# Side steps dealt to the places of an attention phase by weight instead of by number

## The chip, the cores and the metric

One core of a Trainium2 chip runs the whole program. The time is the device time of one execution in microseconds; the median of three runs is given. TensorE (PE) does the matrix products, ScalarE (ACT) the exponentials and evictions, VectorE (DVE) reductions and elementwise work, GpSimd (POOL) and SyncE (SP) here mostly issue DMAs.

## What is computed

Four sequences of 256 tokens (128 channels) pass through two layers. Each layer is a gated attention followed by a gated feed-forward part with experts:

```
x = x + tanh(g_xattn[0]) * xattn0(layernorm(x), ctx)   # causal self attention + cross attention, 16 heads of 8
x = x + tanh(g_ffn[0])   * ffn0(layernorm(x))          # 8 experts of 128 -> 256 -> 128, silu, grouped top 2
x = x + tanh(g_xattn[1]) * xattn1(layernorm(x), ctx)   # cross attention only
x = x + tanh(g_ffn[1])   * ffn1(layernorm(x))          # 8 experts of 128 -> 64 -> 128, gelu, top 2, and a shared one
```

The context has 1601 rows of 64 channels per sequence. All tokens go through all experts and are weighted afterwards, so the work doesn't depend on the routing.

## The kernel before

**Phases.** A phase is the attention of one sequence in one layer; there are eight (`PHASES = 2 * B`, F = 0 to 7). Two sequences run as lanes: phases 0, 1 are layer 0 of sequences 0, 1; phases 2, 3 their layer 1; phases 4 to 7 the same for sequences 2, 3. A phase of layer 0 has self attention (4 cycles, in two groups of heads) and cross attention (26 cycles), one of layer 1 the 26 cycles alone.

**Cycles, units, places.** A cycle works on 128 keys and eight heads. It has two units. On TensorE the first unit is the score products of the cycle (line 1321), the second the value products of the cycle before (line 1354); on ScalarE the first is the exponential of three of four score banks (line 753, the wide one), the second that of the fourth bank. So a phase has 60 units (layer 0) or 52 (layer 1), 448 in all, and line 753 runs 448 times: the n-th exponential tells the place in a trace. The scores of the next cycle wait for the wide exponential of this one.

**Side steps.** Everything else is cut into side steps: the layer norms (`ln_attn`, `ln_ffn`), the transposes (`xT_attn`, `xT_ffn`, `ctxT`), the projections of the next phase's queries, keys and values (`qk_self`, `q_cross`, `keys`, `values`, `v_self`), the split of queries and keys in a high and a low part (`self_split`, `key_split`), the bound on the scores with its check (`bound`, `count`, `shift`), the output projection of the phase before (`yT`, `project`) and the experts (`gate`, `up`, `expert`, or `hidden`, `gelu`, `gateT`, `gated`, `expert1`). In a phase they serve the next attention phase and the feed-forward part of the phase before. `idle` steps issue nothing. The order is written by hand in lists: `SECOND` for phase 0 (with thirteen `turn` steps that transpose the expert weights, and `FIRST_REST` before them), `MIDDLE` for phases 1, 2, 5, 6 (the eight experts of layer 0), `RESTART` for 3 and 4, `FINISH` for 7.

**Places.** `side_slots(F)` gives each step a place, which is the unit behind which it is issued. All engines walk through the same order (`phase_slots`): at each unit its own part of the unit, then its part of the steps of that place. Each engine's queue is in order, so TensorE issues scores, the products of the even place's steps, value products, the products of the odd place's steps, the next scores. The last seven places (`TAIL`) of a phase stay empty, so that what was split last can be placed before the next phase.

**Banks.** The products of most side steps go to one of two spare PSUM banks in turn (`SPARE_PLACE`, by the steps' order). A product waits until the step two before it has been read out of its bank (`spare_take`), by ScalarE or VectorE. A full bank is 128 x 512 values; `gate`, `up`, `expert`, `turn`, `values`, `hidden`, `gated`, `expert1` and the larger `ctxT` and `keys` are such. A gate goes TensorE, ScalarE (tanh, line 820), VectorE (line 1233); an up then VectorE (line 1239); the expert's product needs the up's result, and VectorE sums it (lines 1108, 1110). The router (`router0`) reads `xT` as VectorE copied it from the bank (line 1166). VectorE's key reductions are lines 928 and 930.

**Transfers.** SP places the split keys and queries and the shift rows in the operands of the next phase (lines 535, 539, 638, 646) by DMA, one after another; for a phase of layer 0 the keys of the cross attention stand ahead of the shift rows of the self attention.

Of the kernel before, what the change touches and what calls it, by code (L numbers as in the profile page):

```python
# [191 lines left out]
          ("gateT", 0)] + EXPERTS1)  # L192


UNPLACED = ("key_split", "softmax", "gelu", "setup")
TAIL = 7


def side_steps(F):
    if F in (PROLOGUE, 0):  # L200
        return SECOND if F == 0 else FIRST + FIRST_REST
    if F >= PHASES - 1:
        return FINISH if F < EPILOGUE else AT_END
    return MIDDLE if layer_of(F - 1) == 0 else RESTART


def side_slots(F):

    n = UNITS_OF[F]
    slots = [[] for _ in range(n)]  # L210
    first, steps = 0, side_steps(F)
    if F == 0:
        first = SELF_UNITS - 1
        for i, step in enumerate(FIRST_REST):
            slots[i * first // len(FIRST_REST)].append((PROLOGUE, step))
    places = sum(kind not in UNPLACED for kind, _ in steps)
    room = n - first - (TAIL if F < PHASES - 1 else 0)
    at = 0
    for step in steps:
        slots[first + min(at, places - 1) * room // places].append((F, step))  # L220
        at += step[0] not in UNPLACED
    return slots


# [32 lines left out]
def flamingo(nc, x, ctx_512, g_xattn, g_ffn, Wk, bk, Wq, bq, Wv, bv, Wck, bck, Wcq, bcq, Wcv, bcv, Wp, bp,  # L257
             gate_w, w13, w2, W1q, b1q, W1k, b1k, W1v, b1v, W1o, b1o,
             gate1, Wf1, bf1, Wf2, bf2, Ws1, bs1, Ws2, bs2, route_scale, out):
    with ExitStack() as ctx:  # L260
# [460 lines left out]
        def phase_slots():  # L721

            for step in FIRST:
                yield None, PROLOGUE, step
            for F in range(PHASES):
                for n, steps in enumerate(side_slots(F)):
                    yield FIRST_UNIT[F] + n, F, None
                    for counted, step in steps:
                        yield None, counted, step

            for u in range(2 * len(CYCLES), 2 * len(CYCLES) + 2 * LAG):
                yield u, EPILOGUE, None
            for step in side_steps(EPILOGUE):
                yield None, EPILOGUE, step
# [881 lines left out]
```

## Time and profile before

| what | value |
|---|---|
| median of three runs | 676.82 us (675.86 to 677.89) |
| the profiled execution | 677.07 us, of which the profile's span is 675.0 us |
| TensorE products / weight loads | 551.9 us (82%) / 312.8 us (46%) |
| ScalarE | 505.4 us (75%) |
| VectorE | 337.4 us (50%) |
| GpSimd | 11.6 us (2%) |
| mean granted TensorE clock | 0.965 |
| phases 0 to 7, from first wide exponential to the next phase's | 84.4, 82.7, 76.4, 72.3, 81.9, 82.5, 76.4, 61.4 us (the last to the end of its exponentials) |

The span runs from the first to the last instruction. Before phase 0 lie 31.2 us of loading and first projections, behind phase 7 about 25.8 us for the last feed-forward part. "Busy" is the time in which an engine executes; waits are not in it. Matmuls are pipelined and overlap a little, so the sums of TensorE are not free of overlap. In a row of the timeline the bracket at the end says how long the engine stood idle before the instruction, and what ended that.

### The profile page before, as it was taken

To read this page: it belongs to the slowest core of one execution; us is meant where nothing else is said; L and a number is where in the kernel's file an instruction comes from. 1 tells how busy PE (TensorE), PEld (TensorE's weight loads), DVE (VectorE), ACT (ScalarE), POOL (GpSimd) and SP (SyncE) were. 2 spreads that over 40 slices of the span, in tenths; PEclk is the share of its full clock that TensorE was granted. 3 is DMA by queue.
4 is the path that set the end of the run, shared out by engine and by line. 5 is a ranking of instruction groups with operands and counts; after the bars stand their busy time and mean duration, and the time that the engine had idled before them with its cause. 6 is when DMAs were issued, how large, how long until landed. Compare 5 with 4: busy or idle time off the path is not lost. (4 is left out here: it accounts for less than half of the span.)

```text
span 675.0 us, 24054 instructions
## 1 busy us (share of the span) xinstructions
PE 551.9 (82%) x10635; PEld 312.8 (46%) x10635; DVE 337.4 (50%) x1034; ACT 505.4 (75%) x613; POOL 11.6 (2%) x32
## 2 busy tenths in 40 slices
PE   3669898889988898797887978889988899778755
PEld 2447453555535454344443445455544455334333
DVE  6561471585615855356535582267533675203243
ACT  2359899866898559898786987885699756999832
POOL 3000000000000000000000000000000000000000
PEclk9599999999999999999998989999999999999788
DMA  5374114004020041120401004000410012100000
GB/s 166 105 258 137 55 47 152 3 2 148 16 54 2 2 149 35 26 87 2 150 21 55 33 2 157 6 2 2 149 36 2 3 74 76 34 2 2 2 9 13
DMA packets 30192, 38.45 MB, mean 57 GB/s; under 512 B 10408, under 2 KB 26374, under 8 KB 30086
## 3 DMA queue, kind: packets, MB, share of 16 engines
q1 hardware_dynamic: 29510, 35.30, 15.9%
q8 instruction: 86, 1.41, 0.9%
q0 software_dynamic: 576, 1.57, 0.7%
q14 instruction: 20, 0.16, 0.1%
HBM read 6.77 MB, written 0.52 MB: 11 GB/s over the span
## 5 line engine op out<-in xcount | busy, mean ns | idle before, releaser
L753 ACT ACTIVATE probs<-score_ps 128x1536 f32<-128x1536 f32 (+1 forms) x448 | 432.1, 1010 | 97.9 <-PE score_ps L1321 80.3
L1354 PE MATMUL acc<-probs,vo 128*9 128x256 f32 (+1 forms) x3328 | 222.6, 384 | 9.1 <-ACT probs L753 3.7
L1321 PE MATMUL score_ps<-qo,ko 32*128 32x256 f32 (+1 forms) x1664 | 106.4, 330 | 47.9 <-ACT probs L753 43.7
L1354 PEld LDWEIGHTS acc<-probs,vo 128*9 128x9 f32 (+1 forms) x3328 | 80.5, 91 | 84.9 <-ACT probs L753 20.3
L1321 PEld LDWEIGHTS score_ps<-qo,ko 32*128 32x128 f32 (+1 forms) x1664 | 62.6, 182 | 121.4 <-ACT probs L753 92.3
L1418 PE MATMUL spare<-xT,w13T 128*32 128x256 f32 x1024 | 67.9, 383 | 10.5 <-DVE hidT L1233 5.5
L1026 DVE STREAM_TRANSPOSE turned<-acc 128x512 f32<-128x512 f32 x24 | 17.2, 717 | 89.9 <-PE acc L1354 85.3
L1418 PEld LDWEIGHTS spare<-xT,w13T 128*32 128x32 f32 x1024 | 29.0, 109 | 37.0 <-DVE hidT L1233 13.1
L1418 PE MATMUL spare<-w2T,hidT 128*32 128x128 f32 x1024 | 34.2, 274 | 3.4 <-DVE hidT L1239 3.4
L820 ACT ACTIVATE qp_self<-spare 128x512 f32<-128x512 f32 x32 | 19.0, 595 | 21.2 <-PE spare L1418 20.7
L1233 DVE SCALAR_TENSOR_TENSOR hidT<-qp_self,spare 128x512 f32<-128x512 f32 x32 | 22.0, 687 | 23.5 <-ACT qp_self L820 22.3
L1418 PEld LDWEIGHTS spare<-w2T,hidT 128*32 128x32 f32 x1024 | 27.7, 110 | 10.1 <-DVE hidT L1239 5.7
L1418 PE MATMUL spare<-w_cv,cxT 128*32 128x128 f32 (+1 forms) x816 | 30.9, 289 | 1.6 <-ACT vo L803 1.6
L1239 DVE SCALAR_TENSOR_TENSOR hidT<-hidT,spare 128x512 f32<-128x512 f32 x32 | 22.0, 688 | 20.2 <-PE spare L1418 19.5
L1418 PEld LDWEIGHTS spare<-w_cv,cxT 128*32 128x32 f32 (+1 forms) x816 | 24.6, 116 | 7.3 <-ACT vo L803 1.8
L793 ACT ACTIVATE kf<-spare,qk_b 128x512 f32<-128x512 f32 (+1 forms) x32 | 18.7, 602 | 8.3 <-PE spare L1506 8.2
L1506 PE MATMUL spare<-cxT,w_ck 128*128 128x512 f32 (+1 forms) x64 | 20.7, 423 | 2.6 <-DVE w_ck L1139 2.0
L1180 DVE TENSOR_TENSOR cxT<-spare,cxT 64x512 fp32r<-64x512 f32 (+2 forms) x20 | 9.8, 489 | 24.4 <-ACT cxT L783 23.8
L1418 PE MATMUL spare<-ident,xn 128*32 128x128 f32 x256 | 11.0, 293 | 12.4 <-DVE xn L898 10.4
L803 ACT ACTIVATE vo<-spare 128x512 f32<-128x512 f32 (+1 forms) x32 | 16.7, 521 | 4.2 <-PE spare L1418 4.0
L1110 DVE SCALAR_TENSOR_TENSOR y<-spare,combine,y 128x128 f32<-128x128 f32 x56 | 17.0, 345 | 4.9 <-PE spare L1418 4.8
L1222 DVE SCALAR_TENSOR_TENSOR xs<-spare,gates,xs 128x256 f32<-128x256 f32 x8 | 3.9, 484 | 27.5 <-PE spare L1418 27.5
(191 smaller groups left out, 529.8 us busy)
## 6 DMA issues: line engine op xcount, KB each, us to landing
ko<-kp_cross SPq DMA_DIRECT2D x26, 800.5 KB, 5.8
raw<-in_L_ffn_w_weight SPq DMA_DIRECT2D x12, 256.0 KB, 3.1
qo<-qp_cross SPq DMA_DIRECT2D x24, 128.0 KB, 2.1
cx<-in_ctx SPq DMA_DIRECT2D x4, 384.0 KB
qo_self<-qp_self SPq DMA_DIRECT2D x12, 128.0 KB, 2.3
ko_self<-kp_self POOLq DMA_DIRECT2D x12, 128.0 KB, 2.5
qo<-zeros SPq DMA_DIRECT2D x8, 128.0 KB, 2.2
xs<-in_x SPq DMA_DIRECT2D x4, 128.0 KB, 2.6
```

Of the source, the lines that this page charges most:

```text
L753: act.activation(dst, src, ACT.Exp, scale=SCALE).then_inc(probs_ready, 1)
L793: spare_free(act.activation(kf[:, c0:c1], ps[:, 0:c1 - c0], ACT.Identity, bias=qk_b[:, bias:bias + 1]), use)
L803: spare_free(act.activation(v_cross[lane][0:rows, k0:k0 + n, :, 0:D], ps[0:rows, 0:n * C].rearrange("p (t h d) -> p t h d", t=n, h=H), ACT ...
L820: act.activation(gate_tanh, ps[:], ACT.Tanh, scale=0.5).then_inc(tanh_ready, 1)
L1026: dve.transpose(turned[:].rearrange("p n b w -> p (n b w)"), acc[:]).then_inc(acc_read, 1)
L1110: ins = dve.scalar_tensor_tensor(ffn[lane][:, t, :], src, combine[:, t, e:e + 1], ffn[lane][:, t, :], ALU.mult, ALU.add)
L1233: spare_free(dve.scalar_tensor_tensor(hidT[:, i % 2, :, :].rearrange("p c t -> p (c t)"), gate_tanh, 1.0, ps[:], ALU.add, ALU.mult), use)
L1239: spare_free(dve.scalar_tensor_tensor(hid, hid, 0.5, ps[:], ALU.mult, ALU.mult), use)
L1321: mm = pe.matmul(score_ps[0:keys, at:at + nq], k_op[rows, PAIR * g + n, kt * P:kt * P + keys], q_op[rows, PAIR * g + n, q0:T], start=(n == ...
L1354: mm = pe.matmul(acc[32 * i:32 * i + D + 1, T * n + q0:T * n + T], v_op[0:keys, kt, h, :], probs[0:keys, k % PROBS, at:at + nq], start=(kt ...
L1418: mm = pe.matmul(out[c:d], w[:, c:d], x, start=start, stop=stop, skip_group_check=True)
L1506: mm = pe.matmul(ps[:, 0:c1 - c0], ck_w[layer_of(F + 1)][:, n, :], cxT[lane][:, c0:c1], start=(n == 0), stop=(n == 1))
```

## The change

```diff
-UNPLACED = ("key_split", "softmax", "gelu", "setup")
+WEIGHT = {"key_split": 0, "softmax": 0, "gelu": 0, "setup": 0, "idle": 4, "ln_attn": 5, "ln_ffn": 5, "yT": 2, "self_split": 4,
+          "xT_attn": 5, "xT_ffn": 5, "v_self": 5, "q_cross": 5, "project": 5, "router0": 3, "bound": 5, "count": 3,
+          "shift": 3, "gateT": 4}
+FULL = 10
 TAIL = 7
...
-    places = sum(kind not in UNPLACED for kind, _ in steps)
+    total = sum(WEIGHT.get(kind, FULL) for kind, _ in steps)
     room = n - first - (TAIL if F < PHASES - 1 else 0)
     at = 0
     for step in steps:
-        slots[first + min(at, places - 1) * room // places].append((F, step))
-        at += step[0] not in UNPLACED
+        slots[first + min(at * room // total, room - 1)].append((F, step))
+        at += WEIGHT.get(step[0], FULL)
     return slots
```

Before, the steps of a phase are spread by their number: the k-th counted step gets place `k * room // places`. After, the running sum of weights takes the number's place; kinds that the table doesn't name weigh 10. In phase 1, room is 53, for 55 counted steps before and a total weight of 418 after; in phase 2 it is 45 for the same steps; in phase 0, 46 places from place 7 on for 43 steps and a weight of 322; in phases 3 and 4, 45 and 53 for 39 and 273; in phase 7, 52 for 25 and 145. A full bank then takes 1.27 places in phase 1 and 1.08 in phase 2, an idle step half of one. The places by the two formulas, as kind and number before>after:

```
phases 1, 5: keys0 0>0 keys1 0>1 keys2 2>3 yT 5>5 project 7>6 ln_ffn0 8>6 keys3 9>7 ln_ffn1 10>8 values0 11>9 ln_ffn2 12>10
 xT_ffn 13>11 router0 14>11 gate0 15>12 up0 16>13 gate1 17>14 softmax2,expert0 18>15 up1 19>17 key_split0,gate2 20>18 expert1 21>19
 up2 22>21 key_split1,gate3 23>22 expert2 24>23 up3 25>24 key_split2,gate4 26>26 expert3 26>27 up4 27>28 key_split3,gate5 28>29
 expert4 29>31 up5 30>32 gate6 31>33 expert5 32>34 up6 33>36 gate7 34>37 expert6 35>38 up7 36>40 expert7 37>41 ln_attn0 38>42
 values1 39>43 ln_attn1 40>44 values2 41>45 ln_attn2 42>46 xT_attn 43>47 q_cross 44>47 values3 45>48 bound 47>50 count 49>51 shift 52>52
phases 2, 6: keys0 0>0 keys1 0>1 keys2 2>2 yT 4>4 project 6>5 ln_ffn0 7>5 keys3 8>6 ln_ffn1,values0 9>7 ln_ffn2 10>8 xT_ffn 11>9
 router0 12>10 gate0 13>10 up0 13>11 gate1 14>12 softmax2,expert0 15>13 up1 16>14 key_split0,gate2 17>15 expert1 18>16 up2 18>17
 key_split1,gate3 19>18 expert2 20>20 up3 21>21 key_split2,gate4 22>22 expert3 22>23 up4 23>24 key_split3,gate5 24>25 expert4 25>26
 up5 26>27 gate6 27>28 expert5 27>29 up6 28>30 gate7 29>31 expert6 30>32 up7 31>34 expert7 31>35 ln_attn0 32>36 values1 33>36
 ln_attn1 34>37 values2 35>38 ln_attn2 36>39 xT_attn 36>39 q_cross 37>40 values3 38>41 bound 40>42 count 41>43 shift 44>44
phase 0: turn1 9>9 turn4 13>14 turn8 18>20 ctxT0 19>22 turn11 23>26 ctxT1 24>27 turn12 25>29 xT_attn 26>30 qk_self 27>31 keys0 28>32
 keys3 34>38 v_self 35>40 q_cross 36>40 bound(self) 38>41 values0 39>42 key_split0 40>43 key_split1 42>46 key_split3 45>49
 bound(cross) 46>49 count 48>51 shift 51>52
phases 3, 4: ctxT0 1>0, 1>0 ctxT1 3>3, 4>3 ln_attn2 4>4, 5>5 xT_attn 5>5, 6>6 bound 24>22, 28>26 xT_ffn 25>22, 29>26
 hidden0 26>23, 31>27 hidden2 28>27, 33>31 gelu 30>28, 35>33 shift 42>42, 50>50
phase 7: yT 16>11 project 18>12 ln_ffn2 24>17 xT_ffn 29>20 hidden0 31>22 hidden1 33>26 hidden2 35>29 gelu 37>33 gateT 41>36
 gated0 43>37 gated1 45>41 expert1 47>44 and 49>48
```

## Rows read from the trace of the kernel before

**Rows 1.** The page, part 1: busy time and share of the span by engine.

```profile
PE 551.9 (82%) x10635; PEld 312.8 (46%) x10635; DVE 337.4 (50%) x1034; ACT 505.4 (75%) x613; POOL 11.6 (2%) x32
```

**Rows 2.** The chain of waits in phase 7: start, us, what.

```profile
593.95 1.45 ACT probs L753
595.40 0.04 issue
595.45 0.56 PE score_ps L1321 x7
```

**Rows 3.** Windows, phases 1, 2, 5, 6: length, PE, PEld, DVE, ACT, POOL busy, clock, DMA, GB/s.

```profile
115.57:198.22 82.65, 73.46 (x1471) 41.97 (x1468) 45.07 (x134) 63.85 (x77) 0.00 (x0) 1.00 0.14 45
198.22:274.63 76.41, 67.52 (x1326) 37.91 (x1330) 43.69 (x134) 57.86 (x70) 0.00 (x0) 1.00 0.12 42
428.87:511.38 82.51, 73.78 (x1471) 42.03 (x1468) 45.07 (x134) 63.85 (x77) 0.00 (x0) 1.00 0.11 39
511.38:587.78 76.40, 67.57 (x1326) 37.92 (x1330) 42.46 (x127) 57.86 (x70) 0.00 (x0) 1.00 0.12 42
```

**Rows 4.** Windows of two, two, four and one cycles with 0, 1, 2, 3 banks.

```profile
266.38:270.49 4.11, 3.07 (x52) 1.39 (x56) 0.86 (x6) 3.88 (x5) 0.00 (x0) 1.00 0.03 10
...
618.53:623.15 4.62, 4.62 (x84) 2.39 (x88) 1.29 (x4) 3.88 (x5) 0.00 (x0) 1.00 0.01 4
...
158.16:170.80 12.64, 12.64 (x276) 7.79 (x279) 7.09 (x12) 9.21 (x11) 0.00 (x0) 1.00 0.55 197
...
240.38:244.41 4.03, 3.99 (x88) 2.47 (x85) 2.66 (x6) 2.53 (x3) 0.00 (x0) 1.00 0.97 355
```

**Rows 5.** Windows: expert stretches of phases 2, 1, and one cycle of each.

```profile
212.55:253.09 40.54, 36.50 (x772) 21.52 (x773) 27.67 (x68) 23.70 (x30) 0.00 (x0) 1.00 0.18 63
135.24:174.85 39.61, 36.59 (x764) 21.62 (x760) 27.57 (x67) 24.95 (x31) 0.00 (x0) 1.00 0.19 65
...
141.95:146.53 4.58, 3.29 (x76) 2.14 (x80) 4.34 (x9) 2.54 (x4) 0.00 (x0) 1.00 0.01 2
219.34:224.03 4.69, 3.63 (x67) 1.84 (x70) 4.33 (x14) 2.44 (x4) 0.00 (x0) 1.00 0.02 3
```

**Rows 6.** Waits of PE in 212.55:253.09 (phase 2): us in total, times, longest.

```profile
PE spare L1418 <- DVE hidT L1233: 2.1, 5, 0.7
PE spare L1418 <- DVE hidT L1239: 0.9, 1, 0.9
PE spare L1418 <- DVE y L1108: 0.9, 1, 0.9
```

**Rows 7.** Waits of PE in 135.24:174.85 (phase 1).

```profile
PE spare L1418 <- DVE y L1108: 1.3, 1, 1.3
PE spare L1418 <- DVE hidT L1239: 0.9, 2, 0.7
PE spare L1418 <- DVE hidT L1233: 0.7, 1, 0.7
```

**Rows 8.** Timeline of DVE, phases 1 and 2: start, us, instruction, idle before.

```profile
132.01 0.42 DVE L1166 COPY xT<-spare 128x256 f32<-128x256 f32 x1 [1.28 <-PE spare L1418]
...
222.97 1.81 DVE L928 TENSOR_REDUCE k_range<-kf 128x1 f32<-128x1601 f32 x1
224.82 0.69 DVE L1233 SCALAR_TENSOR_TENSOR hidT<-qp_self,spare 128x512 f32<-128x512 f32 x1
```

**Rows 9.** Timeline of PE, phases 3 and 4, the transposes of the normalized rows.

```profile
283.09 0.65 PE L1418 MATMUL spare<-ident,xn 128*32 128x128 f32 x16 [2.31 <-DVE xn L898]
...
358.00 0.64 PE L1418 MATMUL spare<-ident,xn 128*32 128x128 f32 x16 [3.61 <-DVE xn L898]
```

**Rows 10.** Timeline of SP near the end of phase 0.

```profile
101.00 2.57 SPq L539 DMA_DIRECT2D ko<-kp_cross  x3
105.50 2.14 SPq L646 DMA_DIRECT2D qo_self<-shift_parts  x2
```

**Rows 11.** Windows: the last 5 us of phase 0.

```profile
109.50:114.50 5.00, 3.46 (x56) 1.18 (x48) 0.00 (x0) 4.83 (x6) 0.00 (x0) 1.00 0.04 12
```

**Rows 12.** Windows: a stretch behind the gelu of phase 7.

```profile
631.90:638.70 6.80, 5.96 (x62) 2.63 (x66) 0.41 (x1) 5.15 (x6) 0.00 (x0) 0.50 0.00 0
```

## The prediction

> **What bounds the kernel now.** I read the page's busy shares first: TensorE 82%, ScalarE 75%, VectorE 50% of the span [rows 1]. An average says little here, so I went to the chain of waits. In the last phase it only alternates between scores on TensorE (0.56 us) and the wide exponential on ScalarE (1.45 us) [rows 2]: with no side work a cycle of two places costs their sum and a handover of 0.04 us, and TensorE's other work, the value products, fits beside the exponential. Then the windows by phase: in phases 1, 2, 5 and 6, which carry the eight experts of layer 0, TensorE is busy 73.5 of 82.7 us and 67.5 of 76.4 us, ScalarE only 63.9 and 57.9 [rows 3]. There TensorE is the likelier bound, and its idle time, 8.7 to 9.2 us a phase, is the most that a rearrangement can win.
>
> The price of a cycle comes from windows that begin and end on a wide exponential, so that whole cycles lie in them [rows 4]: no side bank 4.11/2 = 2.05 us, one full bank 4.62/2 = 2.31, two 12.64/4 = 3.16, three 4.03. The second and third bank cost 0.85 and 0.87 us each, the first only 0.26, because it fills the time that TensorE spends waiting for the exponential. So a bank moved from a cycle that has two or three into a cycle that has none saves 0.86 - 0.26 = 0.60 us. That is what a better dealing can earn, and it can earn it only once per cycle that lies at the floor.
>
> By the Trainium skill (Perfetto Trace Analysis, Identifying the Most-Contended Engine) matmul busy time is a poor measure of how close TensorE is to its limit, and the share of weight loads is to be read instead. In the four two-bank cycles those loads take 7.79 of 12.64 us; by that rule TensorE has room there, no bank would cost the full 0.86 us and the sum below would shrink towards nothing. The even steps of 0.85 and 0.87 us per bank [rows 4] speak for a limit on TensorE, so I take these.
>
> **The change, part by part.** Nothing is computed differently: the steps, their order and with it the spare banks' order stay; only the place of each step moves. A step issues all that belongs to it on every engine, so its DMAs move with it.
>
> *Evening out.* I counted banks per cycle from the two formulas. Phase 1, places 12 to 47: of the cycles at the floor before (12, 42, 44, 46) only 46 stays; eleven cycles with two or three banks become nine with two, and eight have one. Phase 2, places 6 to 41: five cycles without a full bank (6, 10, 36, 38, 40) become two (8, 40), and no cycle has three banks where four did. Three cycles less at the floor give 3 x 0.60 = 1.8 us a phase; phases 5 and 6 repeat 1 and 2 within 0.2 us [rows 3], so 7.2 us. In phase 0 the thirteen weight turns are spread, five floor cycles become three: 1.2 us. Phases 3 and 4 hardly move (most steps by 0 to 3 places), phase 7 lies at the floor throughout: 0. Sum **8.4 us**.
>
> *Waits set free.* In the expert stretch four three-bank and six two-bank cycles of phase 2 took 40.54 us where the prices give 4 x 4.03 + 6 x 3.16 = 35.1; in phase 1 39.61 against 35.6 [rows 5]. Part of the excess is named: TensorE waits for VectorE 3.9 us there in phase 2 [rows 6] and 2.9 us in phase 1 [rows 7]. The waits come where VectorE has a long job in its queue, as the 1.81 us reduction over the keys that stands ahead of a gate's product [rows 8], and two full-bank steps of the same place or of neighbouring ones follow at once. With 1.08 places (phase 2) or 1.27 (phase 1) per full bank a score or value product lies between two banks more often. The wait behind the first expert's sum (0.9 us) stays in phase 2, where softmax, gate, expert and up keep their spacing, with some 0.5 us of the others: 2.5 of 3.9 goes. In phase 1 there is one place more after it; I keep 1.1, and 1.8 goes. Four phases: **8.6 us**, bounds none and all 13.6. Phases 3 and 4: TensorE waits 2.31 and 3.61 us for the normalized rows [rows 9], behind the context transposes, of which at least one moves a place forward in each phase. I take 0.5 us each, **1.0 us** (0 to 2).
>
> *New waits.* In phases 1 and 5 the router comes into the place of the transpose it reads, without a product between them: VectorE's copy of 0.42 us [rows 8] lies open, 0.5 us. TensorE runs in order, so the next product and the exponential behind it wait too. The layer norm comes nearer the transpose that reads it; I allow the size of that copy again, 0.4 us in each of the four phases. In phases 3 and 4 the bound and the transpose share a place and the first hidden product follows: 0.5 us each. Together 2 x 0.9 + 2 x 0.4 + 1.0 = **3.6 us**, from 0 to twice that. Bound, count and shift draw together before phases 1, 2, 3, 6 and 7, but scores or values lie between each pair; I cost that at nothing. If this cover is gone it is about one such copy each, some 2.5 us in all, inside the upper end.
>
> *The transfers of phase 0.* The split of the keys follows the first bound on VectorE, now at place 41 instead of 38, and the three key transfers follow the split: they were issued from 101.00 us [rows 10], the self shift stands behind them on SP's queue, and after them 5 us of quiet are left before phase 1's first scores, with a DMA share of 0.04 [rows 11]. I count some four of these gone: three places at 2.05/2 us and the products of the place in which the bound now stands. What could be late next is the shift for the self attention; I take **0.5 us** (0 to 3). In the other phases the keys are split at most one place later and long before their use; POOL's transfers of the self keys have more distance still.
>
> *Phase 7.* Its steps come up to nine places earlier, but all cycles cost 2.05 or 2.31 either way, and after the last place everything waits for the last value product as before. Around the gelu stands a stretch with TensorE granted 0.50 of its clock, which is the 1.2 GHz level [rows 12]; if one comes or goes elsewhere it is worth up to some 3 us, half such a stretch, in either direction. I take 0.
>
> **Sum:** -8.4 - 8.6 - 1.0 + 3.6 + 0.5 = -13.9 us on the profiled execution's own 677.07 us (span 675.0): 663.2. Its median of three runs is 676.82, 0.04% away, which I leave out. **Predicted: 663.2 us.**
>
> **Rivals.** *Evening only.* The waits travel with the expert steps, since each bank still needs ScalarE, VectorE and a free bank: -8.4 + 3.6 + 0.5 = -4.3, 672.8 us. For it: the order of steps and the two banks are unchanged. Against: several waits fall in the places that held two or three full banks.
>
> *Slower: VectorE's queue in the two-bank cycles.* Key splits and softmax weigh 0, so they get no place and fall wherever the sum stands, mostly in cycles that are to be full now. Two cycles of today show the price: two banks with such jobs took 4.58 and 4.69 us [rows 5], 1.47 more than 3.16. Five such jobs in each of four phases: 20 x 1.47 = 29.4 us, in place of the excess of today, 2 x (5.4 + 4.0) = 18.8; with evening and new waits -8.4 - 18.8 + 4.1 + 29.4 = +6.3, 683.4 us. It decides from 23.1/20 = 1.15 us per job. Against: the last split of the keys falls into the first of the four cycles that took 3.16 us on average [rows 4], and nothing shows of it. By the Trainium skill (TensorE: Matmul & The Clock Gate, Architectural detail: the array is 16× 32×32, not 1× 128×128) VectorE's queue is strictly first in, first out; the trace agrees: the product at 224.82 us starts only behind the reduction from 222.97 [rows 8].
>
> *Nothing to even out.* If a cycle's length comes from the round through ScalarE, VectorE and a free bank, and not from TensorE, banks cost the same wherever they stand, and the new waits lie in TensorE's spare time: 677 us. That is what the weight-load rule of that page would make of it. Against it stand four two-bank cycles in which TensorE is busy 12.64 of 12.64 us [rows 4]. A change that didn't move the steps would give the same, but the formulas do move 43 to 56 of them in five phases.
>
> **How the numbers follow.** Forecast 0.55, evening only 0.29, nothing to even out 0.07, VectorE's queue 0.09. The first two are faster by over 0.3% (2 us, about what a measurement of this kernel can tell from no change): 0.84 faster, 0.07 the same, 0.09 slower. The range takes in both: downwards all 13.6 us of waits gone and no new ones (-5.0 and -4.1 more: 654), with a clock stretch less 652; upwards 672.8 of the second case and a little of its upper bound, 674. It leaves out the last two cases and little else.
>
> **What would show it.** Right: phases 1, 2, 5 and 6 shorter by 2 to 5 us each, no cycle over 4.2 us in their expert stretches, four or five fewer cycles at 2.05 us in each pair of them, TensorE's waits for VectorE there below 2 us a phase; phase 0 shorter by about 1 us; phases 3, 4 and 7 within 2 us. Wrong: expert cycles of two banks at 3.6 us or more on average, waits for the gate's product above 3 us a phase, or scores at the start of phase 1 that wait for a transfer.

## The result, and the profile after

The changed kernel takes 673.55 us (median of 17 runs, 667.15 to 678.37) where the kernel before takes 677.40 (17 runs beside them). The ratio, which leaves out the one slow run at 678.37 us, is 0.9933, with a 95% interval of 0.9917 to 0.9949: faster by 0.5 to 0.8%, a third of the 2.0% that was forecast, and at the upper edge of the range (652 to 674 us). The profiled execution took 673.36 us (span 671.3) against 677.07 (675.0), so the two traces differ by 3.7 us where the sum said 13.9.

The page's busy times hardly move [rows 1] (TensorE 556.1 us, ScalarE 505.1, VectorE 338.2): the same work, with other idle time between it.

The windows by phase of the changed kernel, phases 1 to 7 (columns as in [rows 3]):

```profile
115.14:196.95 81.81, 73.36 (x1471) 42.05 (x1468) 45.23 (x134) 64.05 (x78) 0.00 (x0) 1.00 0.14 46
196.95:270.23 73.28, 67.30 (x1326) 37.72 (x1330) 43.83 (x134) 57.75 (x70) 0.00 (x0) 1.00 0.13 44
270.23:342.78 72.55, 58.36 (x1103) 32.08 (x1104) 38.59 (x121) 59.69 (x72) 1.63 (x3) 0.98 0.20 66
342.78:426.79 84.01, 68.00 (x1245) 37.64 (x1234) 40.01 (x121) 65.77 (x79) 1.63 (x3) 0.94 0.15 51
426.79:508.60 81.81, 73.35 (x1471) 42.04 (x1467) 45.24 (x134) 64.06 (x77) 0.00 (x0) 1.00 0.11 39
508.60:581.85 73.25, 67.30 (x1326) 37.71 (x1330) 42.59 (x127) 57.74 (x69) 0.00 (x0) 1.00 0.13 44
581.85:644.43 62.58, 49.35 (x846) 24.22 (x839) 15.44 (x53) 54.43 (x57) 0.00 (x0) 0.92 0.01 4
```

Against the kernel before, phases 1 and 5 are 0.8 and 0.7 us shorter, 2 and 6 both 3.1, together 7.8. Phase 0 is 0.4 us shorter (83.99). Phase 3 is 0.3 us longer, phase 4 2.1, phase 7 and what lies behind it 2.2. These make the 3.7.

**Where the gain came.** The expert stretch, the places in which the eight experts run, did nearly what was forecast. First the kernel before, places 12 to 41 of phase 1 and 10 to 35 of phase 2, cut at wide exponentials; then the same places of the changed kernel:

```profile
130.63:179.52 48.89, 45.62 (x972) 27.20 (x968) 32.43 (x90) 33.98 (x42) 0.00 (x0) 1.00 0.15 53
210.50:257.76 47.26, 42.85 (x923) 25.62 (x915) 32.21 (x89) 30.30 (x39) 0.00 (x0) 1.00 0.16 55
```

```profile
132.04:176.28 44.24, 42.63 (x876) 25.06 (x878) 27.75 (x67) 33.20 (x39) 0.00 (x0) 1.00 0.17 59
209.62:250.92 41.30, 40.37 (x844) 23.64 (x848) 27.88 (x69) 29.23 (x36) 0.00 (x0) 1.00 0.18 63
```

The stretch is 4.7 and 6.0 us shorter. Not all of that is won: some 2.5 to 3 us of TensorE's work has left these places for others. What counts is the idle time of TensorE, length less busy time: 3.27 to 1.61 us and 4.41 to 0.93. TensorE's waits for VectorE fell from 2.9 to 1.6 us and from 3.9 to 0.9. Those before are [rows 6, 7], to which the wider windows used here add none; those in the same two windows of the changed kernel are (phase 1, then phase 2; us in total, times, longest):

```profile
PE spare L1421 <- DVE hidT L1236: 1.1, 1, 1.1
PE spare L1421 <- DVE y L1111: 0.5, 1, 0.5
...
PE spare L1421 <- DVE y L1111: 0.7, 1, 0.7
PE spare L1421 <- DVE xT L1169: 0.2, 1, 0.2
```

**Where it was given back.** Idle time of the whole phase, less that of the stretch, gives what lies outside: 5.92 to 6.84 us in phase 1, 4.48 to 5.05 in phase 2. TensorE's waits in the whole of phase 1, in the kernel before and then in the changed one, tell what grew:

```profile
PE score_ps L1321 <- ACT probs L753: 4.9, 10, 1.0
...
PE acc L1354 <- issue: 0.7, 1, 0.7
...
PE score_ps L1324 <- ACT probs L756: 3.0, 5, 1.0
PE spare L1421 <- DVE xT L1169: 1.2, 2, 0.6
PE acc L1357 <- issue: 1.1, 1, 1.1
...
PE spare L1421 <- DVE xn L901: 0.5, 1, 0.5
```

The wait for the wide exponential shrank, because side work now fills it. New are the waits for the normalized rows (`xn`) and their transposed copy (`xT`), and a longer one for TensorE's own sequencer ("issue"). Added up outside the stretch over phases 1, 2, 5 and 6, the wait for the exponential is 5.9 us shorter; the waits for `xn` and `xT` bring 5.7 us where there were none, the sequencer's ahead of value products 1.8 more, and the rest, balanced, 1.2: together 8.6.

Two patterns stand behind these. The first is steps of neighbouring places that now share one. TensorE and VectorE in the cycle of place 10 of phase 1 (3.08 us before, 3.81 now):

```profile
129.99 0.65 PE L1421 MATMUL spare<-ident,xn 128*32 128x128 f32 x16 [0.46 <-DVE xn L901]
130.76 0.42 DVE L1169 COPY xT<-spare 128x256 f32<-128x256 f32 x1 [0.83 <-PE spare L1421]
131.25 0.31 PE L1421 MATMUL spare<-router_w,xT 128*32 128x8 f32 x16 [0.61 <-DVE xT L1169]
131.49 0.51 PE L1324 MATMUL score_ps<-qo,ko 32*128 32x256 f32 x8
```

The transpose waits 0.46 us for the layer norm, and the router behind it 0.61 for VectorE's copy of the transposed rows; the scores, and so the exponential, come behind both. Place 46 (2.06 to 3.03) shows the same, with the query's product in the router's place: it waits 0.6 us for that copy. In place 38 of phase 2 (2.05 to 3.48) the transpose waits 0.52 us for the layer norm. The second pattern is the shift, now one place behind the count whose flag it reads; place 52 of phase 1:

```profile
187.70 0.15 DVE L978 TENSOR_SCALAR flag<-spare 1x1 int32<-1x1 f32 x1 [0.28 <-PE spare L1532]
...
189.22 0.28 DVE L910 CAST shift_parts<-qf_cross 16x256 fp32r<-16x256 f32 x1 [1.37 <-DVEq L990]
...
189.22 1.05 PE L1357 MATMUL acc<-probs,vo 128*9 128x256 f32 x16 [1.12 <-issue]
```

Flag, value load and branch follow each other without cover, and the value product waits for TensorE's own sequencer. In the kernel before the flag was old when it was read: the same product stood 0.69 us there, and the one in phase 2, which stands 0.97 in the changed kernel, 0.57:

```profile
266.91 1.05 PE L1354 MATMUL acc<-probs,vo 128*9 128x256 f32 x16 [0.57 <-issue]
```

**Phases 3 and 4** show a third one. The first context transpose moved from place 1 to place 0. The changed kernel's VectorE and TensorE in the second cycle of phase 3 and at the transpose of the normalized rows behind it, then the same in phase 4:

```profile
272.89 1.41 DVE L1183 TENSOR_TENSOR cxT<-spare,cxT 64x512 fp32r<-64x512 f32 x2 [8.20 <-ACT cxT L786]
274.33 0.72 DVE L1029 STREAM_TRANSPOSE turned<-acc 128x512 f32<-128x512 f32 x1
275.31 1.05 PE L1357 MATMUL acc<-probs,vo 128*9 128x256 f32 x16 [2.81 <-ACT probs L756]
280.47 1.08 PE L1421 MATMUL spare<-ident,xn 128*32 128x128 f32 x16 [2.16 <-DVE xn L901]
...
345.45 1.41 DVE L1183 TENSOR_TENSOR cxT<-spare,cxT 64x512 fp32r<-64x512 f32 x2 [6.96 <-ACT cxT L786]
346.88 0.72 DVE L1029 STREAM_TRANSPOSE turned<-acc 128x512 f32<-128x512 f32 x1
347.70 1.14 PE L1357 MATMUL acc<-probs,vo_self 128*9 128x256 f32 x16 [2.20 <-DVE turned L1029]
355.00 0.79 PE L1421 MATMUL spare<-ident,xn 128*32 128x128 f32 x16 [1.08 <-DVE xn L901]
```

The context's subtraction (L1183) waits for ScalarE's copy, and the reading of the finished accumulator (L1029) stands behind it on VectorE. Until that is done the next value product, which starts the accumulator anew, can't go: 2.81 us and 2.20 us, the first put down to the exponential because that ended last by the record. The cycles grow from 2.72 to 4.56 and from 1.86 to 5.60 us (some of the last in a stretch at half the clock). Every run shows it: with the transpose in place 0 (the changed kernel, e2, e5, e6 and e7 below) these cycles take 4.4 to 6.0 us, with it in place 1 (the nine others) 2.72 in phase 3 and 1.9 to 2.0 in phase 4. The wait for the normalized rows did shorten, as forecast, from 2.31 to 2.16 and from 3.61 to 1.08 us [rows 9].

### The profile page after: what moved, and what is told of

Read it like the earlier page. It is cut to its first block and busy times, and to the rows that moved or that the text cites. A ratio compares the mean times of both kernels' runs of the same rounds, so it can differ in the third digit from the quotient of the medians.

```text
span 671.3 us, 24053 instructions
## 1 busy us (share of the span) xinstructions
PE 556.1 (83%) x10635; PEld 314.9 (47%) x10635; DVE 338.2 (50%) x1034; ACT 505.1 (75%) x613; POOL 11.6 (2%) x32
## 5 line engine op out<-in xcount | busy, mean ns | idle before, releaser
L1029 DVE STREAM_TRANSPOSE turned<-acc 128x512 f32<-128x512 f32 x24 | 17.2, 717 | 63.4 <-PE acc L1357 63.2
L1183 DVE TENSOR_TENSOR cxT<-spare,cxT 64x512 fp32r<-64x512 f32 (+2 forms) x20 | 9.8, 489 | 41.3 <-ACT cxT L786 40.6
L1357 PE MATMUL acc<-probs,vo_self 128*9 128x256 f32 (+1 forms) x256 | 15.0, 357 | 2.2 <-DVE turned L1029 2.2
```

Of the source, the lines that this page charges most:

```text
L1029: dve.transpose(turned[:].rearrange("p n b w -> p (n b w)"), acc[:]).then_inc(acc_read, 1)
L1357: mm = pe.matmul(acc[32 * i:32 * i + D + 1, T * n + q0:T * n + T], v_op[0:keys, kt, h, :], probs[0:keys, k % PROBS, at:at + nq], start=(kt ...
```

## Experiments

Each ratio is to the kernel before, with its 95% interval; each phase length is from the run's own profile. The diffs are against the changed kernel where nothing else is said.

**e1: the weights in phases 1, 2, 5 and 6 alone. e2: in phases 0, 3, 4 and 7 alone.** In the other phases each counted step weighs 1, as before.

```diff
+    by_weight = F in (1, 2, 5, 6)          # e2: (0, 3, 4, 7)
+    weigh = lambda kind: WEIGHT.get(kind, FULL) if by_weight else int(kind not in UNPLACED)
...
-        at += WEIGHT.get(step[0], FULL)
+        at += weigh(step[0])
```

> Weights in phases 1, 2, 5 and 6 alone; phases 0, 3, 4 and 7 deal by number as before. Theory (the gain of the expert stretches is real, and the other phases give part of it back): phases 1 and 5 shorter than before by 0.7 to 0.9 us, 2 and 6 by 3.1, the rest as before, so 7 to 8 us under the kernel before, a ratio of about 0.989. Rival (the granted clock, 0.953 after against 0.965 before, took the gain, wherever the steps stand): the clock stays near 0.953 and the ratio near the 0.993 of the whole change.

> Weights in phases 0, 3, 4 and 7 alone, the expert phases by number. Theory: phases 3 and 4 longer by 0.3 and 2.1 us, phase 7 by about 1, phase 0 shorter by 0.4: 2 to 4 us over the kernel before, a ratio of about 1.005. Rival (clock): whatever the clock gives, between 0.995 and 1.01, with no one place that explains it.

Measured: e1 0.9882 (0.9855 to 0.9910), e2 1.0058 (1.0034 to 1.0083). In e1 the four phases have the lengths of the changed kernel (81.74, 73.25, 81.99, 73.26 us), and as the granted clock is 1.00 there in e1, in the changed kernel and in the one before, it has no part in their gain. In e2 phases 2, 5 and 6 have those of before (76.41, 82.52, 76.41; phase 1, with a stretch at half the clock in it, 84.22), phases 3 and 4 together are 1.0 us longer (2.4 were expected), phase 7 and what lies behind it 2.2. So the gain lies in the expert phases, and dealing out the rest by weight gives about half a per cent of the time back.

**e3: the context transposes of phases 3 and 4 back behind the first cycle.**

```diff
+        if step == ("ctxT", 0) and F in (3, 4):
+            place = max(place, 1)
```

> The changed kernel with one step moved back: the first context transpose of phases 3 and 4 at place 1 instead of 0, so that VectorE reads the accumulator of the phase before ahead of it. Theory: the waits of 2.8 and 2.2 us ahead of the second value product of phases 3 and 4 go, and with them 1.8 us in the second cycle of phase 3 and 3.7 in that of phase 4, so 4 to 5.5 us under the changed kernel, a ratio of about 0.986 to the kernel before; the granted clock rises by some thousandths, as two half-clock stretches lie there. Rival (clock): the wait goes, but other half-clock stretches take its place: 0.991 or more.

Measured: 0.9887 (0.9856 to 0.9919), some 3 us under the changed kernel where 4 to 5.5 were expected. The second cycles are back at 2.72 and 1.99 us. But the cycle of place 6 in phase 4 went from 5.67 to 7.20: the normalized rows are late again. Phases 3 and 4 as wholes are 73.52 and 81.90 us, 1.0 longer and 2.1 shorter than in the changed kernel, at a lower granted clock (0.95 and 0.92 against 0.98 and 0.94); the profile shows the rest of the gain in phases 0 and 7 and behind them, where this kernel deals as the changed one does. The context step has a price on either side. That the earlier place is the dearer one is shown better by the next run.

**e7: the same step by itself, on the kernel before.** Only the first context transpose of phases 3 and 4 moves from place 1 to 0.

> The kernel before, and only the first context transpose of phases 3 and 4 a place earlier (0 instead of 1). Theory: its VectorE work passes the reading of the output's accumulator, so the second cycle goes from 2.72 and 1.86 us to some 4.5 and 5.6: 5.5 us slower, a ratio of 1.008, or 1.005 if later cycles give some back. Rival (the recorded forecast): an earlier context shortens the wait for the normalized rows, 0.5 us gained in each phase, a ratio of 0.9985.

Measured: 1.0075 (1.0045 to 1.0105). Phase 3 is 75.36 us instead of 72.30, phase 4 85.04 instead of 81.94, with the new length in the cycle of place 2 (5.88 and 5.32 us). Its VectorE and TensorE there, in phase 3:

```profile
275.59 1.41 DVE L1183 TENSOR_TENSOR cxT<-spare,cxT 64x512 fp32r<-64x512 f32 x2 [10.01 <-ACT cxT L786]
277.02 0.72 DVE L1029 STREAM_TRANSPOSE turned<-acc 128x512 f32<-128x512 f32 x1
...
278.00 1.86 PE L1357 MATMUL acc<-probs,vo 128*9 128x256 f32 x16 [2.81 <-ACT probs L756]
```

The same order and the same wait of 2.81 us as in the changed kernel, with nothing else moved (the product itself is longer here, in a stretch at half the clock). This settles the sign: a place earlier costs some 3 us a phase (3.06 and 3.10 here; against e8, e10 and e11, which deal these phases as before and have the same granted clock there within 0.02, 2.1 to 3.5).

**e4: the change with its three neighbour pairs drawn apart again.** The context rule of e3; no transpose of normalized rows in one place with the step ahead or behind; the shift two places later.

```diff
...
+        if before and (before[0] in ("xT_attn", "xT_ffn") or step[0] in ("xT_attn", "xT_ffn")):
+            place = max(place, low + 1)
+        if step[0] == "shift" and F in (0, 1, 2, 5, 6):
+            place += 2
```

> The changed kernel with three kinds of neighbours drawn apart: the context transpose as in the run before; no transpose of normalized rows in one place with the step ahead of it or behind it; the shift two places later in phases 0, 1, 2, 5 and 6. Theory: 4 to 5.5 us from the context transpose, about 1 us for each of eight transposes that now wait less (6 to 8 us together), 0.4 us for each of five shifts: 10 to 14 us under the changed kernel, about 661 us, a ratio of 0.972 to 0.980, which is the forecast that had been made for the change itself. Rival (clock): not under 0.988.

Measured: 663.8 us, 0.9789 (0.9758 to 0.9819), 9.8 us under the changed kernel. With e9_best10 below it is the fastest kernel of the study. Its time is near the 663.2 us forecast for the change, but it is another kernel and no support for that sum. Phases 1 and 5 are 80.05 and 79.99 us, 2 and 6 72.91. The windows of phases 1 and 2, to be held against those of the changed kernel:

```profile
112.68:192.73 80.05, 73.02 (x1471) 42.00 (x1468) 45.21 (x134) 64.12 (x77) 0.00 (x0) 1.00 0.15 47
192.73:265.65 72.92, 67.13 (x1326) 37.73 (x1330) 43.84 (x134) 57.66 (x70) 0.00 (x0) 1.00 0.13 44
```

The profiled run's mean granted clock is 0.950, below the 0.953 of the slower changed kernel: the clock isn't what kept the changed kernel from this time.

**e5: the transposes apart, alone. e6: the shift later, alone.** Each is one of the two rules above, on the changed kernel.

> The changed kernel, and no transpose of the normalized rows in one place with the step ahead of it or behind it. Theory (drawn-together steps lay VectorE's copies open): the cycles of places 10 and 46 of phases 1 and 5 (3.81 and 3.03 us) and 38 of phases 2 and 6 (3.48 us) fall, by some 1 us a phase once what moves into the next cycle is paid; in phases 3 and 4 little (two cycles become 6 us together in either order). 4 us in all, a ratio of 0.987 to the kernel before. Rival (the clock took the rest of the gain, not the waits): phases 1, 2, 5 and 6 keep their 81.8 and 73.3 us, and the ratio stays at 0.993.

> The changed kernel, and the shift of phases 0, 1, 2, 5 and 6 two places later, so two places or more behind the count that it reads. Theory: the idle 1.0 to 1.2 us of TensorE at places 52 (phases 0, 1, 5) and 42 and 44 (phases 2, 6) shrink, 0.4 to 0.6 us in each of four phases and 1 to 1.6 us in phase 0, 3 us in all, a ratio of 0.989. Rival (this issue time belongs to the shift wherever it stands, or the clock took the gain): 0.993, and the idle time moves along with the shift.

Measured: e5 0.9876 (0.9848 to 0.9903). Phases 1 and 5 fall to 80.35 and 80.59 us, by 1.5 and 1.2 where about 1 was expected. Phases 2 and 6 stay at 73.3, where 1 us was expected: place 38 falls from 3.48 to 2.31 us, and places 40 and 42 take it all, 2.33 to 2.67 and 2.55 to 3.41. There the transpose has only been pushed against the bound and the count behind it. TensorE in the two cycles, phase 2:

```profile
258.64 0.29 PE L1532 MATMUL spare<-q_sign,bounds 128*48 128x256 f32 x1 [1.25 <-DVEq L969]
...
261.76 0.61 PE L1362 MATMUL acc<-probs,vo 128*9 128x256 f32 x7 [0.96 <-issue]
```

The bound waits 1.25 us for signs that are not yet written. So the rule is right where there is room behind, and moves the wait where there is none.

e6 came out at 0.9919 (0.9894 to 0.9944), nearer to the rival's 0.993 than to the 0.989 expected. The cycles speak for the theory: phases 1 and 5 are 0.6 and 0.5 us shorter, 2 and 6 0.4 each, place 52 of phase 0 went from 3.68 to 2.05 us (0.56 of it came back in place 54). By the cycles the rule is worth some 3 us, as expected, and but for those 0.56 us the idle time didn't move along; the time shows 0.9 us of it, with an interval of 1.7 us either way, and that difference stays open.

**e8: the shift two places earlier, on the kernel before.**

> The kernel before, and only the shift of phases 0, 1, 2, 5 and 6 two places earlier, so about one place behind the count that it reads. Theory: TensorE stands 1.0 to 1.2 us ahead of the product behind the shift where it stood about 0.5, so 0.4 to 0.5 us more in each of four phases and up to 1.6 in phase 0: 2 to 3.5 us slower, a ratio of 1.003 to 1.005. Rival (the recorded forecast: scores or values lie between, so the place costs nothing): 1.000.

Measured: 1.0052 (1.0019 to 1.0085) in time, but the profile shows less: phases 2 and 6 are 0.3 and 0.5 us longer, the cycle of place 48 of phase 0 0.56, and phases 1 and 5 not at all. In phase 1 the flag had come earlier in its cycle, ahead of the scores, and TensorE stood 0.55 us, no longer than before (0.69). A place is too coarse a measure: what counts is how much other work of TensorE lies between the flag and the product, which comes 1.1 us (phase 2) and 1.3 us (phase 1) behind the flag here and 1.37 us behind it in phase 1 of the changed kernel. The time says more than the profile can account for, and that difference stays open.

**e10 and e11: two single moves on the kernel before**, read in the phases' lengths of one profiled run each.

```diff
+        if step == ("router0", 0) and F in (1, 5):     # e11: ("expert", 7) and F in (2, 6)
+            place += -1                                # e11: place += 1
```

> The kernel before, and only the router of phases 1 and 5 a place earlier (13 instead of 14), into the place of the transpose that it reads. To be read in the phases' lengths, since it is too small for the time. Recorded forecast: the copy of 0.42 us lies open, 0.5 us a phase. Rival (a router beside its transpose costs what the cycle at place 10 of the changed kernel shows against the kernel before, and nothing comes back): 0.7 to 1.0 us a phase.

> The kernel before, and only the last expert's product of phases 2 and 6 a place later (32 instead of 31), out of the three-bank cycle of 5.03 us into a cycle that has one bank and 2.38 us. To be read in the phases' lengths. By the forecast's prices the banks alone gain nothing here (4.03 and 2.31 become 3.16 and 3.16, +0.02). Theory (the excess of the crowded cycle is a wait and is set free): the two cycles go from 7.41 to 6.3 to 6.6 us, 0.8 to 1.1 us a phase. Rival (the waits travel with the step): 7.4 us as before, no gain.

e10: phases 1 and 5 are 0.47 and 0.48 us longer than in the kernel before, all of it in the cycle of place 12 (2.05 to 2.65 us) but for 0.1 that returns. This is the forecast's 0.5, and its reason; VectorE and TensorE in that cycle:

```profile
130.32 0.42 DVE L1169 COPY xT<-spare 128x256 f32<-128x256 f32 x1 [1.29 <-PE spare L1421]
130.80 0.31 PE L1421 MATMUL spare<-router_w,xT 128*32 128x8 f32 x16 [0.62 <-DVE xT L1169]
131.04 0.51 PE L1324 MATMUL score_ps<-qo,ko 32*128 32x256 f32 x8
```

e11: no gain, 76.40 us in both phases as before. The theory missed, and how it missed is instructive. The crowded pair of cycles did fall, from 7.41 to 6.85 us. Of TensorE in the kernel before, the last expert's product in its crowded cycle, and the next transpose:

```profile
251.53 1.08 PE L1418 MATMUL spare<-w2T,hidT 128*32 128x128 f32 x32 [0.92 <-DVE hidT L1239]
...
257.74 0.65 PE L1418 MATMUL spare<-ident,xn 128*32 128x128 f32 x16
```

and the same two in e11:

```profile
249.83 1.08 PE L1421 MATMUL spare<-w2T,hidT 128*32 128x128 f32 x32 [0.48 <-DVE hidT L1242]
...
256.05 0.65 PE L1421 MATMUL spare<-ident,xn 128*32 128x128 f32 x16 [0.67 <-DVE xn L901]
```

The wait ahead of the product shrank by 0.44 us, and a new one of 0.67 stands ahead of the transpose (its cycle, place 36, went from 2.41 to 2.96). Between the two lies a chain that this move leaves as long as it was: the experts' sum, the layer norm's row of small VectorE operations, the normalized rows. A later product makes the chain late at its other end. In the changed kernel the transpose of place 39 waits likewise, 0.52 us.

**e9_best10 and e9_best8: the mends of e4, phase 7 by number, and a full bank at 10 or at 8.**

```diff
+    by_weight = F in (0, 1, 2, 3, 4, 5, 6)     # below, e9_best10: FULL in place of 8
+    weigh = lambda kind: WEIGHT.get(kind, 8 if F in (1, 2, 5, 6) else FULL) if by_weight else int(kind not in UNPLACED)
```

> The three mends of e4 together, and phase 7 dealt out by number as in the kernel before (its steps up to nine places later than with the weights). Theory: phase 7 costs what its clock stretches cost, it returns from 62.3 to some 61 us, and the rest stays as in e4: a ratio of 0.977 (0.974 to 0.980). Rival (phase 7 does not hang on its dealing): its length stays at 62.3 and the ratio at 0.979.

> As e9_best10, and a full bank weighs 8 instead of 10 in phases 1, 2, 5 and 6: the transposes, turns and router before the experts stand further apart, the experts a little closer. Theory (steps of half weight drawn together are what is left to win): the early cycles of phases 1 and 2 fall by up to 1 us a phase and the expert stretch pays back about as much: a ratio of 0.973 to 0.978. Rival (the price of a bank above the first decides alone): the same number of floor cycles or one more, 0 to 0.6 us a phase longer, 0.977 to 0.981.

Measured: 0.9790 (0.9768 to 0.9812) for 10 and 0.9856 (0.9830 to 0.9882) for 8. With phase 7 by number it is 60.33 us against 62.27 in e4, as the theory had it, but the time is that of e4. In the profiled runs phase 0, dealt alike in both, came out 2.4 us longer; the times alone tell neither expectation of e9_best10 from the other. The weight of 8 is worse, as its rival said and by more: phases 1 and 5 grow to 82.1 us, 2 and 6 are only 0.2 shorter.

## Why the prediction was right or wrong

The sign, the place of the gain and its mechanism held; the size was off by 10.2 us of 13.9. Two steps failed: the new waits were put at 2.6 us in the expert phases and measured 8.6, and the earlier context transpose was booked as a gain and is a loss. The time lies next to the rival "evening only" (672.8 us), and inside the range only because that took the rival in. But the rival's mechanism is not what happened: the waits did not travel with the expert steps, they went there, and others came at other steps.

| term (us, against the kernel before) | forecast | measured |
|---|---|---|
| phases 1, 2, 5, 6: evening out, waits set free, new waits | -7.2 - 8.6 + 2.6 = -13.2 | -7.8 |
| phases 3 and 4 | -1.0 + 1.0 = 0 | +2.3 |
| phase 0 | -1.2 + 0.5 = -0.7 | -0.4 |
| phase 7 and behind it | 0 | +2.2 |
| sum | -13.9 | -3.7 |

*Evening out and waits set free: right in the expert stretch, nearly to the size.* The forecast puts all of the freed waits and one of the three filled floor cycles of each phase there: 8.6 + 4 x 0.6 = 11.0 us. TensorE's idle time fell by 1.66 and 3.48 us, and in the same places of phases 5 and 6 by 1.41 and 3.50, over four phases 10.0. The waits for VectorE alone fell by 1.3 and 3.1 us, and by 1.1 and 3.1 in phases 5 and 6: together the 8.6 that was forecast, though split otherwise (1.8 and 2.5). No cycle of the stretch is over 4.2 us, and its two-bank cycles average 3.3. The rival "VectorE's queue" is out: it needed 1.15 us above 3.16 for each job that falls into a two-bank cycle. Of the nine such cycles of phases 1 and 2 seven take 3.12 to 3.31 us, one 3.73 and one 4.18, on average 0.2 us above. "Nothing to even out" is out as well: phases 2 and 6 are 3.1 us shorter each with the same work in them, by idle time of TensorE that the stretch lost. A sign that missed: phases 1 and 5 are 0.8 and 0.7 us shorter, where 2 to 5 were named.

By the Trainium skill (Perfetto Trace Analysis, Identifying the Most-Contended Engine) TensorE's headroom is to be read from the share of peak rate that its products reach and from the share of weight loads, not from its busy time. In phase 2's stretch the loads take 23.64 of 41.30 us, a share of 57%, and TensorE is busy 40.37. By the loads there would be much room, by the busy time 0.93 us for a mere dealing; in e4 the same places again take 41.3 us. So for this question the busy time was the better guide here.

*New waits: the failed step, mis-sized.* "Together 2 x 0.9 + 2 x 0.4 + 1.0 = 3.6 us, from 0 to twice that", of which 2.6 in these four phases. Outside the stretch the forecast had two filled floor cycles a phase and these new waits, -4.8 + 2.6 = -2.2; TensorE's idle time there grew by 0.92 and 0.57 us, and by 1.14 and 0.63 in phases 5 and 6, +3.3 in all. The evening out is not what failed: the wait for the exponential fell by 5.9 us there. The new waits are 8.6 us instead of 2.6. The price of one was nearly right: e10 measures 0.5 us for the router beside its transpose, and TensorE waits 0.6 for that copy in the changed kernel. What was missed is their number. The copy is waited for at four places and not at two, since the query's product came into the transpose's place in phases 1 and 5 as the router did; the normalized rows are waited for some 0.5 us at six places, where 0.4 at four had been allowed. "Scores or values lie between each pair; I cost that at nothing" failed too for the count and the shift: 0.4 to 0.6 us a phase (e6), within the 2.5 us named as the price if the cover is gone. e4, which undoes both, gets 4.3 us back in the four phases. What would bring back the other 4.3 stays open; e5 and e11 show two ways in which a freed wait returns, at the bound behind the transpose and through the chain from the experts' sum to the next transpose.

*Phases 3 and 4: the wrong sign.* "At least one moves a place forward in each phase. I take 0.5 us each, 1.0 us (0 to 2)." The wait for the normalized rows shortened, but the step passed the reading of the finished accumulator on VectorE's queue, which I hadn't looked at. e7 measures the move alone, on the kernel before, at some 3 us lost in each phase. On the changed kernel e3 gives less back, 1.1 us in the two phases together, at a lower clock and with the normalized rows late again; how much of the +2.3 us is the move and how much the clock stays open. The transposes beside the bound cost what was said: the cycles of places 22 and 26 grew by 2.2 us each, but drawing them apart (e4) takes 2.0 us out of each and puts 1.4 to 1.5 into the next, so the crowding itself is worth 0.5 to 0.6 us a phase and the rest is work that moved.

By the Trainium skill (TensorE: Matmul & The Clock Gate, Architectural detail: the array is 16× 32×32, not 1× 128×128) VectorE's queue is strictly first in, first out. The rows at 272.89 and 274.33 agree: the accumulator's reading starts 0.03 us after the subtraction that waited 8.20 us for its data.

*Phase 0* came out within 0.3 us of the forecast, which shows little. The key transfers did move later, issued at 102.68 us instead of 101.00 [rows 10], and no wait for them shows; but its length differs by up to 1.7 us between runs of one dealing (84.41 in the kernel before, 82.73 in e10). *Phase 7* was costed at nothing within 3 us, and with what lies behind it lost 2.2. Half of that is the phase itself. The profiles with the weights there have 61.2 to 62.6 us, those by number 60.1 to 61.5; between runs with the same granted clock in the phase, within 0.01, the weights are 0.8 to 2.0 us longer, so the dealing is worth about 1. The other half lies behind the phase, 25.83 to 26.89 us at a granted clock of 0.80 and then 0.71. That follows the clock and not the dealing: e10 and e11, both by number, take 27.5 us at 0.66 and 25.6 at 0.80.

## What to carry to other kernels

A weight for each step evens out the engine that the weights count, and only that one: read for every pair of steps that the new dealing draws together what the second waits for, and for every step moved forward whose work on the in-order engines it now passes. Price the crowding with a cycle of the kernel, then count all the pairs, since single prices of half a microsecond were right here and their number was not. Afterwards look at idle time inside and outside the stretch that was to gain: work that has left a stretch looks like a gain in its length.

## What the hardware showed unexpectedly

A branch on a value costs TensorE idle time even when the value is old, and more when it has just been written: 1.12 us ahead of the next product behind a fresh flag and 0.57 behind an old one; VectorE stood 1.37 us at its own. On TensorE's sequencer the dear part is the loading of the value, here the fresh flag (phase 1, changed kernel; nanoseconds, start in us), the branch behind it, and the loading of the old one (phase 2, kernel before):

```profile
L1365 PEldq TENSOR_LOAD <-flag x1: 561/561/561, 187.9 to 187.9; - x1
L1368 PEldq COMPARE_BRANCH x1: 63/63/63, 188.8 to 188.8; - x1
...
L1362 PEldq TENSOR_LOAD <-flag x1: 303/303/303, 265.8 to 265.8; - x1
```

From the start of the load to the product (189.22 and 266.91) it is 1.3 and 1.1 us, of which the scores issued ahead cover a part. By the Trainium skill (Advanced Engine Details and Errata, Control Flow Timing) a compare-and-branch takes about 108 ns; the record here has 63, and either is small beside the load.

The granted clock falls to 0.50 (the 1.2 GHz level) in stretches of some us, in places that differ from run to run. One place stands out: the second cycle of phases 3 and 4, where TensorE waits for the accumulator when the context transpose is in place 0. In the five profiles with that dealing the clock fell there in eight of ten cycles (mean 0.68 to 0.78), in the nine others in none of eighteen. What makes the clock fall stays open. Before its new stretch at 584 us the changed kernel's TensorE was busy 2.22 of 3.40 us; the kernel before shows the same 2.22 of 3.40 in the same place and keeps the full clock just behind it, so this row doesn't tell why. The changed kernel, ahead of the stretch and in it, and then the kernel before in the place ahead:

```profile
580.60:584.00 3.40, 2.22 (x40) 1.07 (x40) 1.07 (x3) 3.08 (x5) 0.00 (x0) 1.00 0.02 5
584.05:587.40 3.35, 3.35 (x36) 1.33 (x33) 1.34 (x5) 2.65 (x3) 0.00 (x0) 0.50 0.00 0
```

```profile
586.50:589.90 3.40, 2.22 (x40) 1.04 (x40) 1.04 (x3) 3.08 (x5) 0.00 (x0) 1.00 0.00 0
```

Phases in which such stretches lie can't be compared to better than a few us: phase 0, dealt alike in e4 and e9_best10, took 81.56 and 84.00 us, at a granted clock of 0.86 and 0.73 between 41 and 53 us.

Phases 1, 2, 5 and 6, in which the clock stayed whole in all profiles but e2's, repeat within 0.2 us from run to run where they are dealt alike, which is why the study reads their lengths beside the time.
